# Softmax row sums of an attention kernel: summed over the key blocks by VectorE instead of TensorE

### Which function is being tuned?

```python
scores = jnp.einsum('bqhd,bkhd->bhqk', qf, kf) * SCALE      # 16 heads, d = 128 + 64
attn = jax.nn.softmax(scores.astype(jnp.float32), axis=-1).astype(qf.dtype)
out = jnp.einsum('bhqk,bkhd->bqhd', attn, v).reshape(b, s, NH * D_V)
return out @ wo.T
```

### What was edited?

For every item, VectorE now adds the tile `at_sb` into an accumulator `lac_sb` of 128 partitions x 1024 queries in f32 (the first of 64 is a copy). The two ones products of each item are gone. At the end of a half, two f32 products with a column of f32 ones sum the accumulator over its 128 partitions into `lp`. ScalarE's wait before it overwrites a tile of `at_sb` is for the VectorE addition of four items ago, no longer for the ones product. There are two accumulators, used in turn by the halves.

```diff
+    ones_f = alloc("ones_f", [P, 1], F32)
...
+        lac = alloc("lac_sb", [P, 2, HF], F32)
...
                 if idx >= 4:
-                    _w(sc, pat, idx - 3)
+                    _w(sc, ladc, idx - 3)
                 exd.inc(sc.activation(atb[:, idx % 4, 0:HF], ...
...
             def emit_av(j):
+                _w(t, exd, idx + 1)
...
-            def emit_ones(j):
-                _w(t, exd, idx + 1)
...
-                if HF == 1024:
-                    t.matmul(lp[0:1, 0:512], ones_bf[:],
-                             atb[:, idx % 4, 0:512],
-                             start=(ks == 0), stop=(ks == NKS - 1),
-                             tile_position=(0, 0))
-                    mm = t.matmul(lp[32:33, 512:1024], ones_bf[:],
-                                  atb[:, idx % 4, 512:1024],
-                                  start=(ks == 0), stop=(ks == NKS - 1),
-                                  tile_position=(0, 32))
...
+            def emit_lacc(j):
+                _w(v, exd, idx + 1)
                 if ks == 0:
+                    if ph >= 2:
+                        _w(v, lrm, ph - 1)
+                    ladc.inc(v.tensor_copy(lac[:, qh % 2, 0:HF],
+                                           atb[:, idx % 4, 0:HF]))
                 else:
+                    _w(v, ladc, ladc.v)
+                    ladc.inc(v.tensor_tensor(lac[:, qh % 2, 0:HF],
+                                             lac[:, qh % 2, 0:HF],
+                                             atb[:, idx % 4, 0:HF], ALU.add))
...
             def emit_post(qh):
-                _w(sc, pat, (ph + 1) * NKS)
...
+                _w(t, ladc, (ph + 1) * NKS)
+                _w(t, bsd)
+                if ph >= 1:
+                    _w(t, rbd, ph)
+                for o, wd in cks:
+                    mm = t.matmul(lp[0:1, o:o + wd], ones_f[:],
+                                  lac[:, qh % 2, o:o + wd],
+                                  start=True, stop=True)
+                lrm.inc(mm)
+                _w(sc, lrm, ph + 1)
+                rcd.inc(sc.activation(rl[:, 0:HF], lp[0:1, 0:HF], AF.Ln))
...
                 if j >= 1:
-                    emit_ones(j - 1)
                     emit_av(j - 1)
+                    emit_lacc(j - 1)
```

More of the change, by code:

```diff
@@ L177, in build_program @@
         v.memset(ones_bf[:], 1.0)
+        v.memset(ones_f[:], 1.0)
         v.memset(eps_r[:], RMS_EPS)
@@ L695, in build_program @@
         pat = Ctr(nc, "c_pat")
+        ladc = Ctr(nc, "c_ladc")
+        lrm = Ctr(nc, "c_lrm")
         rcd = Ctr(nc, "c_rcd")
@@ L924, in emit_ones @@
                 ph = h * 2 + qh
-                _w(t, exd, idx + 1)
+                _w(v, exd, idx + 1)
                 if ks == 0:
-                    _w(t, bsd)
-                    if ph >= 1:
-                        _w(t, rbd, ph)
-                if HF == 1024:
-                    t.matmul(lp[0:1, 0:512], ones_bf[:],
-                             atb[:, idx % 4, 0:512],
-                             start=(ks == 0), stop=(ks == NKS - 1),
-                             tile_position=(0, 0))
-                    mm = t.matmul(lp[32:33, 512:1024], ones_bf[:],
-                                  atb[:, idx % 4, 512:1024],
-                                  start=(ks == 0), stop=(ks == NKS - 1),
-                                  tile_position=(0, 32))
-                else:
[L940 to L944, removed]
+                    if ph >= 2:
+                        _w(v, lrm, ph - 1)
+                    ladc.inc(v.tensor_copy(lac[:, qh % 2, 0:HF],
+                                           atb[:, idx % 4, 0:HF]))
+                else:
+                    _w(v, ladc, ladc.v)
+                    ladc.inc(v.tensor_tensor(lac[:, qh % 2, 0:HF],
+                                             lac[:, qh % 2, 0:HF],
+                                             atb[:, idx % 4, 0:HF], ALU.add))
             def emit_post(qh):
```

### What did one profiled run look like?

How to read it: one execution, slowest core, us unless ns; L and a number is a source line. 1 busy time by engine, 2 the same in 40 slices (tenths; PEclk the granted TensorE clock), 3 DMA queues, 4 the chain that set the end, 5 groups by cost and what they waited for, 6 DMA issues and landing times. The chain is left out here.

```text
span 9376.9 us, 115405 instructions; the slowest of 8 cores (9331.5 to 9376.9 us)
## 1 busy us (share of the span) xinstructions
PE 8202.1 (87%) x41904; PEld 3195.1 (34%) x41904; DVE 1481.2 (16%) x2732; ACT 3150.2 (34%) x3465; POOL 703.3 (8%) x1160
## 2 busy tenths in 40 slices
PE   7868899898998989989899896779979978978986
PEld 3335423333233332333323331334324433433432
DVE  2134501111011110111100110421011011111101
ACT  2204465555655556555565553110000000000000
POOL 0000000000000000000000000001221121122122
PEclk8978999999999999999999997889999999999998
DMA  4326400000000000000000003244574475466456
GB/s 64 68 62 111 67 7 2 9 9 9 7 2 9 9 9 7 2 9 9 9 8 2 8 3 83 110 146 153 188 223 160 168 223 181 149 212 196 148 185 206
DMA packets 329876, 757.58 MB, mean 81 GB/s; under 512 B 88323, under 2 KB 90371, under 8 KB 320773
## 3 DMA queue, kind: packets, MB, share of 16 engines
q0 software_dynamic: 235840, 609.59, 22.2%
q1 hardware_dynamic: 93510, 140.61, 5.0%
HBM read 491.41 MB, written 62.91 MB: 59 GB/s over the span
## 5 line engine op out<-in xcount | busy, mean ns | idle before, releaser
L905 ACT ACTIVATE at_sb<-scp,bias_sb 128x1024 bf16<-128x1024 f32 x2048 | 2280.2, 1114 | 1072.7 <-PE scp L888 1050.3
L917 PE MATMUL avp<-at_sb,V_sb 128*128 128x512 bf16 x4096 | 1261.1, 390 | 10.7 <-DVE aob L969 10.7
L874 PE MATMUL scp<-qfn,kf_sb 128*128 128x512 bf16 x4096 | 1258.5, 390 | 0.0
L1228 PE MATMUL e_d<-e_wd,e_fuse 128*128 128x512 bf16 x2048 | 803.6, 392 | 287.9 <-DMA e_wd<-wd 214.1
L1180 PE MATMUL e_g<-e_h1t,e_gw 128*128 128x512 bf16 x4096 | 935.0, 382 | 81.7 <-DVE e_fuse L1198 30.1
L1185 PE MATMUL e_u<-e_h1t,e_uw 128*128 128x512 bf16 x4096 | 925.8, 379 | 0.0
L931 PE MATMUL lp<-at_sb,ones_bf 128*1 128x512 bf16 x2048 | 786.0, 384 | 35.1 <-ACT at_sb L905 32.5
L888 PE MATMUL scp<-qfp,k_pe 64*128 64x512 bf16 x2048 | 810.4, 396 | 0.0
L884 PE MATMUL scp<-qfp,k_pe 64*128 64x512 bf16 x2048 | 810.3, 396 | 0.0
L1232 PE MATMUL e_d<-e_wd,e_fuse 128*128 128x512 bf16 x2048 | 802.2, 392 | 0.0
L935 PE MATMUL lp<-at_sb,ones_bf 128*1 128x512 bf16 x2048 | 786.0, 384 | 0.0
(11 more groups left out here) (155 smaller groups left out, 6191.4 us busy)
## 6 DMA issues: line engine op xcount, KB each, us to landing
e_wd<-wd POOLq DMA_DIRECT2D x512, 512.0 KB, 3.5
e_gw<-wg POOLq DMA_DIRECT2D x256, 512.0 KB, 3.5
e_uw<-wu POOLq DMA_DIRECT2D x256, 512.0 KB, 4.3
xw<-x_full POOLq DMA_DIRECT2D x64, 512.0 KB, 5.2
d_xo<-x_own SPq DMA_DIRECT2D x16, 1024.0 KB, 7.6
h_sp<-d_h1b SPq DMA_DIRECT2D x16, 1024.0 KB, 3.9
e_h1r<-h_sp SPq DMA_DIRECT2D x16, 1024.0 KB, 11.3
out<-e_ob SPq DMA_DIRECT2D x16, 1024.0 KB, 5.0
```

Of the source, the lines that this page charges most:

```text
L874: t.matmul(scp[idx % 2][:, o:o + wd], kf[:, ks * P:(ks + 1) * P], qfn[hb][:, q0 + o:q0 + o + wd], start=True, stop=False)
L905: exd.inc(sc.activation(atb[:, idx % 4, 0:HF], scp[idx % 2][:, 0:HF], AF.Exp, bias=bias[:, 0:1], scale=SCALE))
L917: t.matmul(avp[:, o:o + wd], Vt[:, ks, :], atb[:, idx % 4, o:o + wd], start=(ks == 0), stop=(ks == NKS - 1))
L1228: t.matmul(dn_ps[j][:, 0:512], fuse[:, ic, tsl * P:(tsl + 1) * P], wdb[gli % 3][:, ici, 0:512], start=(ic == 0), stop=(ic == 63))
```

### How long did it take before?

| | before |
|---|---|
| time, median of 2 runs | 10051.68 us (9879.91 to 10223.45) |
| time of the profiled execution | 9378.46 us |
| span of the slowest core in it | 9376.9 us |
| granted TensorE clock, mean of that core | 0.932 |
| TensorE matmul busy | 8202.1 us (87%) |
| ScalarE busy | 3150.2 us (34%) |
| VectorE busy | 1481.2 us (16%) |
| exponentials (L905), 2048 | 2280.2 us busy |
| ones products (L931, L935), 4096 | 786.0 us busy each line |
| products with V (L917), 4096 | 1261.1 us busy |

### What happened to the run time?

Run time went down by 4.1%.

| | before | after |
|---|---|---|
| median of the timed executions | 10014.41 us (10 runs, 9375.05 to 10286.59) | 9518.95 us (11 runs, 8996.97 to 9781.72) |
| profiled execution, span of the slowest core | 9376.9 us | 8996.1 us |
| granted TensorE clock, mean of that core | 0.932 | 0.931 |
| TensorE busy | 8202.1 us (87%) | 7669.9 us (85%) |
| VectorE busy | 1481.2 us (16%) | 3971.9 us (44%) |

The changed kernel takes 0.9593 times as long, with a 95% interval of 0.9566 to 0.9621.

What follows compares the result with a forecast made beforehand. TensorE's order sets the pace before; afterwards a loop through the exponential, at 1.36 us per item. The loop gives 492 us, half ends cost 160: -330 us, so 10052 becomes about 9720, with a slower clock 9700 us, range 9250 to 9890.

Steps and rivals of the forecast that it cites:

- the 20 us: Timed runs: a slower clock makes the removed ones products worth slightly more, taking about 9720 us to 9700 us.
- a loop over two items: Attention loop: exponential, product with V and next scores take 2.72 us for two items, 1.36 us each.
- the term for signalling: Attention loop: about 0.1 us, added to 1.65 us and 0.97 us in the loop of two items.
- The addition: VectorE, per item: 1.225 us plus 0.10 us idle, so 1.33 us, just inside 1.36 us, with four buffers of slack.
- The way in which the kernel could have become slower: Mixed bf16 and f32 addition of 1.6 us or more lets VectorE pace the loop, about 10200 us; slower by over 2%: 0.07.
- The half ends: TensorE stands still for the last addition and two f32 products: about 5 us, 32 times, costing 160 us.
- the row that was borrowed: Half ends: the broadcast's row, 101.0/32 = 3.2 us, taken as the time of the two f32 products.
- the loop: Attention loop without the ones products: 2048 items x 0.24 us gives 492 us.

### Why was the prediction right, and which terms were mis-sized?

**The main cause.** TensorE set the pace of the attention loop, and the change takes 0.31 us of ones products out of each of 2048 items, while the additions that replace them fit on a VectorE that was mostly idle (16% busy). With the ones products left in and the additions put beside them the kernel took 9368.8 us, against 9365.0 us before: beside TensorE's work the additions cost nothing, and the ones products were the price. The profiled span fell from 9376.9 to 8996.1 us, 381 us, of which 369 us lie in the attention stage; the prediction summed 330 us for it.

The timed median fell by more, 495 us, from 10014.41 us to 9518.95 us; the prediction had carried its 330 us over to a median of 10051.68 us, added some 20 us for a slower clock in the timed executions, and given 9700 us. The timed executions of one kernel lie up to 912 us apart (before) and 785 us (after). The 114 us by which the median fell more than the profiled span are not accounted for here, and no run tests the 20 us; what bears the argument out is the profiled span, not how near 9700 us came to the median.

**Only 0.22 of the 0.31 us came.** The prediction said that without the ones products TensorE alone would need 1.29 us per item, but that the exponential would then arrive too late for the product with V, and that a loop over two items would set 1.36 us. That held: items of the changed kernel come in pairs of 1.30 and 1.47 us, and in every second one the weight load of the product with V stands 0.12 us behind the end of the exponential. With the product with V and the addition emitted one item later, items took 1.295 us and the kernel 8874.6 us. The size was off a little: 1.385 us instead of 1.36 us, because the term for signalling, from the end of the exponential to the product with V, was 0.15 us and not 0.1 us. A cheaper item was to be had as well: in the kernel before the exponential starts 0.54 us behind the scores, and its instruction records show two waits ahead of it, 0.055 us apart, of which the second is for a buffer that had long been free. With these two waits of the changed kernel in the other order, two items took 2.71 us instead of 2.77 us and the kernel 8942.9 us, where it had taken 8997.0 us.

**The addition was sized right.** The prediction took 1.225 us and 0.10 us for the wait for its own last result, 1.33 us, from an addition of two f32 tiles. The addition of a bf16 tile to an f32 accumulator takes 1.225 us as well, and where they ran back to back the additions started every 1.329 us. The way in which the kernel could have become slower, an addition of 1.6 us, needed a mixed addition to be dearer than an f32 one, and it is not. The Trainium skill gives for an f32 `tensor_tensor` of N elements (N + 151)/0.96 ns (VectorE: DVE Perf Modes, "The TRN2 errata"); for 1024 that is an estimate of 1224 ns, and the trace agrees with 1225 ns. The same page says in "What auto-detection actually checks" that a two-source operation gets a faster mode only if every tensor is 16-bit; the trace agrees in so far as one 16-bit operand beside an f32 one brought nothing.

**The half ends were mis-sized.** The prediction charged about 5 us for each of 32, 160 us in all: a last addition of 1.33 us, perhaps one more in the queue, and f32 products of 3.2 us by the row of the broadcast. Measured were about 80 us, which is the 2.1 us per half end in the middle of a head and 3.0 us between heads. TensorE waited 34.5/32 = 1.08 us for the last addition, since VectorE is only 0.21 us behind ScalarE at that point and no addition is queued. The f32 products took 66.5/32 = 2.08 us, not 3.2 us, because the row that was borrowed is mostly a row at half clock. Of the 128 instructions of the broadcast before, 76 ran wholly while the granted clock was 0.5 (1.2 of 2.4 GHz) and took 1048 to 1188 ns each; the 24 that ran wholly at 1.0 took 587 to 663 ns. Of the 128 of the new products 112 ran at 1.0, at 589 to 592 ns; the other 16, at four half ends, took up to 1061 ns. The broadcast itself fell by (101.0 - 80.5)/32 = 0.64 us per half end. Two logarithms of 0.57 and 0.59 us in a row became one of 1.01 us. The two errors, 449 us instead of 492 us from the loop and 80 us instead of 160 us given back, partly cancel; the remaining 12 us came outside the attention stage.

### What carries over to other kernels?

When a busy engine's work moves to an idle one, its slot is not the gain: look at what arrives next in the loop, here the exponential, which by the rows of before ends 1.65 us after its scores start, 0.04 us after the shortened TensorE sequence (1.29 + 0.32 us) would want it, and follow the dependency round to get the new period. Charge the idle engine start to start, not by busy time alone (1.329 us here for 1.225 us of work). Of several waits ahead of an instruction on the path, put the one that is met last at the end: each that stands behind it adds its own time to the path, 0.055 us here. And before a row's time is borrowed for other work, look at the clock that was granted while it ran: the f32 products were priced at 3.2 us from a row that ran mostly at half clock, and took 2.08 us.

### What did the runs show of the hardware that was not expected?

A semaphore wait that had been met long ago still cost 0.055 us on ScalarE when it stood behind the wait for the scores. The exponential started 0.49 us after the scores with one wait, 0.55 us with two and 0.60 us with three (the kernel with ones products and additions together), and moving the met wait ahead of the open one gave the 0.055 us back.

The f32 products ran at two speeds, and the granted clock tells them apart. The windows view shows the stretch of the four broadcast products at a half end of the kernel before, of the changed kernel, and of the kernel with the waits in the other order (the last but two of each line's figures is the granted clock):

```profile
2445.86:2449.31 3.45, 3.45 (x5) 1.00 (x6) 0.00 (x0) 0.00 (x0) 0.00 (x0) 0.54 0.00 0
2343.42:2345.47 2.05, 2.05 (x5) 0.71 (x6) 0.00 (x0) 0.00 (x0) 0.00 (x0) 0.92 0.03 8
3099.37:3103.10 3.73, 3.73 (x5) 1.18 (x6) 0.00 (x0) 0.00 (x0) 0.00 (x0) 0.50 0.00 0
```

The clock fell from 1.0 to 0.5 (from 2.4 to 1.2 GHz) at 2446.17 us in the first, 0.31 us after the products began; at 2345.15 us in the second, during the last of them; and at 3099.33 us in the third, just ahead of them. Before it fell TensorE had stood idle for 2.78 us in the first; in the second and third it had stood idle for 1.03 and 1.02 us, run the f32 sums for 1.88 us, and stood idle again for 2.40 us. So what TensorE did in the half end doesn't alone set when the clock falls; what else does stays open. The attention stage ran at 0.5 for 588 us of 4588 us before and for 565 us of 4218 us after.
